# The rotary sum on GpSimd instead of VectorE, in a fused attention and mixture-of-experts kernel

**Profile.** How to read it: one execution, slowest core, us unless ns; L and a number is a source line. 1 busy time by engine, 2 the same in 40 slices (tenths; PEclk the granted TensorE clock), 3 DMA queues, 4 the chain that set the end, 5 groups by cost and what they waited for, 6 DMA issues and landing times. The chain is left out here.

```text
span 1540.5 us, 26455 instructions
## 1 busy us (share of the span) xinstructions
PE 1343.5 (87%) x7853; PEld 1170.8 (76%) x7853; DVE 1097.1 (71%) x2321; ACT 811.0 (53%) x1883; POOL 688.3 (45%) x737
## 2 busy tenths in 40 slices
PE   3899989998999899975235999979999999999996
PEld 3788868887888688863125999968888888888885
DVE  7688777886877688736524888878667776677665
ACT  3677666766766677634003778843334334333431
POOL 2455545554555455512775555566412322232221
PEclk8999999999999899997577999979999999999998
DMA  5200000000650000009323666663010111101003
GB/s 172 70 15 1 3 22 15 1 2 23 272 221 1 2 1 2 1 17 307 106 102 118 199 202 203 201 191 89 28 48 27 51 32 50 48 27 54 27 20 120
DMA packets 85572, 119.12 MB, mean 77 GB/s; under 512 B 7744, under 2 KB 67168, under 8 KB 85344
## 3 DMA queue, kind: packets, MB, share of 16 engines
q1 hardware_dynamic: 75872, 93.66, 19.1%
q0 software_dynamic: 7152, 22.03, 4.4%
q10 hardware_dynamic: 2448, 2.23, 0.4%
HBM read 64.80 MB, written 53.08 MB: 77 GB/s over the span
## 5 line engine op out<-in xcount | busy, mean ns | idle before, releaser
L933 POOL TENSOR_TENSOR gqa_prob<-gqa_prob,gqa_rinv 128x128 f32<-128x128 f32 (+3 forms) x260 | 213.6, 851 | 201.5 <-DVE gqa_rinv L1120 201.5
L459 POOL TENSOR_TENSOR lin_qn<-lin_q,lin_rn 128x512 f32<-128x512 f32 x64 | 75.4, 1179 | 300.4 <-DVE lin_rn L609 282.8
L985 ACT ACTIVATE gqa_prob<-ps,gqa_nmax 128x128 f32<-128x128 f32 (+3 forms) x260 | 133.8, 527 | 75.5 <-DVE gqa_nmax L1091 75.4
L926 POOL TENSOR_TENSOR gqa_t<-gqa_swap,sinr 128x512 f32<-128x512 f32 x80 | 104.6, 1308 | 110.9 <-ACT gqa_swap L972 110.9
L1091 DVE CUSTOM_DVE_ANT_0 ps<-ps,mask 128x128 f32<-128x128 f32 (+3 forms) x260 | 119.3, 516 | 8.4 <-PE ps L110 6.6
L108 PE MATMUL ps<-gqa_k_hi,gqa_q_hi 128*128 128x128 f32 (+3 forms) x260 | 89.9, 346 | 31.1 <-DVE gqa_q_lo L1114 14.5
L108 PE MATMUL ps<-lin_w_hi,lin_xT_hi 128*128 128x512 f32 x256 | 107.3, 419 | 7.9 <-DVE lin_w_lo L595 7.9
L1130 DVE TENSOR_TENSOR gqa_pT_lo<-ps,gqa_pT_hi 128x512 fp32r<-128x512 f32 (+1 forms) x198 | 105.8, 586 | 0.0
L109 PE MATMUL ps<-lin_w_lo,lin_xT_hi 128*128 128x512 f32 x256 | 104.2, 407 | 0.0
L110 PE MATMUL ps<-lin_w_hi,lin_xT_lo 128*128 128x512 f32 x256 | 103.6, 405 | 0.0
L601 DVE TENSOR_TENSOR lin_qk<-lin_q,lin_ksum 128x512 f32<-128x512 f32 x64 | 73.9, 1154 | 37.0 <-ACT lin_ksum L555 36.2
(11 more groups left out here) (319 smaller groups left out, 4578.2 us busy)
## 6 DMA issues: line engine op xcount, KB each, us to landing
expert_rows<-gqa_zero SPq DMA_DIRECT2D x35, 512.0 KB, 6.4
ex_rows<-expert_rows SPq DMA_DIRECT2D x70, 256.0 KB, 2.7
expert_out<-ex_y SPq DMA_DIRECT2D x68, 256.0 KB, 2.2
wd<-in_wed SPq DMA_DIRECT2D x4, 1024.0 KB, 10.6
moe_rows<-moe_sum ACTq DMA_DIRECT2D x17, 128.0 KB, 1.7
x<-in_x SPq DMA_DIRECT2D x4, 512.0 KB, 6.6
xn_rows<-xf SPq DMA_DIRECT2D x4, 512.0 KB, 2.9
gqa_raw<-in_wq SPq DMA_DIRECT2D x4, 512.0 KB, 4.5
```

The lines of the kernel that those rows point to most:

```text
L459: nc.gpsimd.tensor_tensor(qn[:, t, :].rearrange(each, h=GH), q[:, t, :].rearrange(each, h=GH), rn[:, t, :].unsqueeze(2).to_broadcast([P, G ...
L926: nc.gpsimd.tensor_tensor(t2[:, r % 2, :], swap[:, r % 2, :], sinr[:, batch * S:(batch + 1) * S], ALU.mult).then_inc(t2_done.sem, 1)
L933: last = nc.gpsimd.tensor_tensor(at, at, rinv[:, n % 2, i:i + 1].to_broadcast([P, (i + 1) * P]), ALU.mult)
L985: nc.scalar.activation(prob[:, n % 2, off[i]:off[i + 1]], score(n, i), ACT.Exp, bias=nmax[:, n % 2, i:i + 1], scale=-1.0, accum_out=rsum[: ...
```

**Old kernel.**

| view | value |
|---|---|
| median of the runs | 1541.27 us |
| span of the profiled execution | 1540.5 us |
| busy share of the span: PE, DVE, ACT, POOL | 87%, 71%, 53%, 45% |
| stretch 45 to 665 us, busy us of 620: PE, DVE, ACT, POOL | 584.08, 479.36, 425.29, 313.71 |
| granted TensorE clock in that stretch | 0.98 of full speed |

**Task.**

```python
# one of two branches on the same layer-normed x [4, 512, 256]; H=256, HQ=16, HKV=4, D=128
x = rmsnorm(hidden_states, ln1_w)
q = (x @ wq).reshape(B, S, HQ, D).transpose(0, 2, 1, 3)
k = (x @ wk).reshape(B, S, HKV, D).transpose(0, 2, 1, 3)
v = (x @ wv).reshape(B, S, HKV, D).transpose(0, 2, 1, 3)
q = q * cos + rotate_half(q) * sin        # the rotary embedding
k = k * cos + rotate_half(k) * sin
scores = jnp.einsum('bhqd,bhkd->bhqk', q, k) / jnp.sqrt(jnp.float32(D))   # k repeated per group
scores = jnp.where(causal, scores, jnp.float32(-1000000000.0))
attn = jax.nn.softmax(scores, axis=-1)
o = jnp.einsum('bhqk,bhkd->bhqd', attn, v).transpose(0, 2, 1, 3).reshape(B, S, HQ * D)
x = resid + o @ wo
...                                        # router, top 4 of 32 experts, shared expert
```

**Modification.** The sum of the two products is computed by GpSimd, right behind its own product with the sine and ahead of the scaling of the rows; VectorE's program no longer has it. Buffers, data types and waits are the same.

```diff
             @block.gpsimd
-                for st in (t2_done, prob_done):
+                for st in (t2_done, rot_done, prob_done):
                     st.start(pool)
...
+                def add(g, kind, n):
+                    r = rotation(kind, n)
+                    pool.wait_ge(*t1_done.of(g, r))
+                    pool.wait_ge(*t2_done.of(g, r))
+
+                    pool.wait_ge(*rot_lo.of(g, r - 2))
+                    nc.gpsimd.tensor_tensor(rot[:, r % 2, :], t1[:, r % 2, :], t2[:, r % 2, :], ALU.add).then_inc(rot_done.sem, 1)
...
                         if s % REP == 0:
                             turn(g, "k", s // REP)
+                            add(g, "k", s // REP)
                         if s == 0:
                             normalise_rows(g, -1)
                         turn(g, "q", s)
+                        add(g, "q", s)
                         if s > 0:
                             normalise_rows(g, s - 1)
...
             @block.vector
-                for st in (w_lo, wo_lo, t1_done, rot_done, rot_lo, v_lo, max_done, rinv_done, pT_lo, o_lo, x2_added):
+                for st in (w_lo, wo_lo, t1_done, rot_lo, v_lo, max_done, rinv_done, pT_lo, o_lo, x2_added):
...
-                def add(g, kind, n):
-                    r = rotation(kind, n)
-                    dve.wait_ge(*t1_done.of(g, r))
-                    dve.wait_ge(*t2_done.of(g, r))
-
-                    dve.wait_ge(*rot_lo.of(g, r - 2))
-                    nc.vector.tensor_tensor(rot[:, r % 2, :], t1[:, r % 2, :], t2[:, r % 2, :], ALU.add).then_inc(rot_done.sem, 1)
...
                             cosines(g, "k", 0)
                             transposed(g, -2)
-                            add(g, "k", 0)
                             values(g, 0)
                             low(g, "k", 0)
                             cosines(g, "q", 0)
-                            add(g, "q", 0)
                             low(g, "q", 0)
...
                             maxima(g, 0)
-                            add(g, "q", 1)
                             invert(g, 0)
...
                                 add_x2(g, s // REP - 1)
-                            if s % REP == 0:
-                                add(g, "k", s // REP)
-                            add(g, "q", s)
                             invert(g, s - 1)
```

**Predicted.** The prediction took VectorE to set the pace in the plain steps and TensorE to be continuous in the output-projection steps. About 30 steps at 0.7 us add 21 us to 1541 us, giving 1562 us, range 1551 to 1571 us.

**Outcome.** New time over old: 1.0094, so slower.

The changed kernel took 1556.34 us (median of 4 runs, 1550.84 to 1561.08) against 1541.66 us before (4 runs): 14.7 us slower, a ratio of 1.0094 with a 95% interval of 1.0064 to 1.0125. The profiled execution was the longest of its runs, 1561.08 us with a span of 1559.3 us.

What follows compares the result with a forecast made beforehand.

Steps and rivals of the forecast that it cites:

- the step that pays: Plain steps: VectorE sets the pace, period 6.89 us, idle only 0.61 us, so taking the sum off it frees no time.
- the chain: Plain steps, t1 to q_lo: grows by 0.62 us plus some 0.1 us, about 0.7 us, as GpSimd's sum is longer.
- 1.306 us assumed from the product: Sum on GpSimd: assumed to take as long as its product of the same shape, against 0.689 us on VectorE.
- one more hand-over: Between engines, on the way from t1 to q_lo: a guessed extra of some 0.1 us.
- the steps that give nothing back: Output-projection steps: q_lo comes about 1.3 us earlier, but TensorE is continuous there and gains nothing.
- The rival: Output-projection steps: VectorE bounds them too, 21 us come back, time stays at 1541 us; within half a per cent given 0.09.
- 0.7 us a step: Plain steps: each grows to about 7.6 us, since q_lo, o_lo and three pT_lo stand in order behind the chain.
- about 30 steps: Steps that pay: VectorE's 48 waits for q_hi, less 15 or 16 in output-projection steps.
- the k steps: Steps with a k projection: one sum hides and the other costs about nothing.
- 30 x 0.7 = 21 us: Grouped attention: total loss forecast, about 30 paying steps at 0.7 us each.
- The predicted 1562 us: Whole kernel: forecast time, range 1551 to 1571 us, chance of slower 0.86.

**Why the prediction was right in direction and range, and where its sum was off.**

**The main cause.** The kernel is slower because in the plain steps, those with neither a k projection nor an output projection, VectorE sets the pace and has nothing to do between the cosine product t1 and q_lo but wait. The sum sits in that wait, and on GpSimd it takes 1.284 us instead of 0.689 us. The plain period grew from 6.90 to 7.32 us; 24 such steps make 10.1 of the measured 14.7 us (9.9 to 19.3 us by the interval). With the sum on GpSimd in the plain steps alone, 32 of 80 sums, the plain period was 7.31 us and the kernel took 1557.12 us, 1.05% more than the kernel before, about as much as the full change (0.94%). With all sums left on GpSimd and VectorE's low part of the attention output, o_lo, put into the wait, the plain period fell to 6.74 us and the kernel to 1542.27 us, 0.22% above the kernel before.

**Right: the step that pays, and the chain.** The forecast was that the chain from t1 to q_lo grows by the difference of the two durations, 0.62 us. From t1's start to q_lo's start it went from 2.10 us (251.46 to 253.56) to 2.74 us (260.95 to 263.69), by 0.64 us. The start of it in the kernel before:

```profile
251.46 0.68 DVE L1074 TENSOR_TENSOR gqa_t<-ps,cosr 128x512 f32<-128x512 f32 x1
```

The sum itself took 1.284 us, a little less than the 1.306 us assumed from the product. The extra 0.1 us guessed for one more hand-over was too much; the chain shows about 0.05 us beyond the measured durations (1.284 - 0.689 = 0.595 us). In the Trainium skill, GPSIMD Engine Reference, section "Key points", VectorE is put at about twice GpSimd's speed in elementwise work. By that rule, the trace agrees: 1284 / 689 ns is 1.86.

**Right: the steps that give nothing back.** The forecast was that q_lo comes 1.3 us earlier in the output-projection steps and that this gains nothing, since TensorE is continuous there. VectorE's timeline in such a step, first in the kernel before and then in the changed one:

```profile
232.98 0.69 DVE L1100 TENSOR_TENSOR accT<-accT,ps 128x512 f32<-128x512 f32 x1 [2.03 <-PE ps L110]
...
234.97 0.99 DVE L1114 TENSOR_TENSOR gqa_q_lo<-gqa_rot,gqa_q_hi 128x512 fp32r<-128x512 f32 x1 [0.61 <-ACT gqa_q_hi L990]
```

```profile
242.50 0.69 DVE L1110 TENSOR_TENSOR accT<-accT,ps 128x512 f32<-128x512 f32 x1 [2.05 <-PE ps L110]
243.10 0.17 DVE L1122 RECIPROCAL gqa_rinv<-gqa_rsum 128x4 f32<-128x4 f32 x1
243.19 0.66 DVE L1116 TENSOR_TENSOR gqa_q_lo<-gqa_rot,gqa_q_hi 128x512 fp32r<-128x512 f32 x1
244.98 0.69 DVE L1126 TENSOR_TENSOR gqa_o_lo<-ps,gqa_o_hi 128x512 fp32r<-128x512 f32 x1 [1.14 <-ACT gqa_o_hi L1009]
```

q_lo starts 0.69 us after the accumulation's start; before it was 1.99 us (232.98 to 234.97), so it is 1.30 us earlier. VectorE then waits 1.14 us for the output's high part o_hi, which ScalarE itself awaited for 5.03 us from TensorE. This step, in batch 0, has a lower TensorE clock in the changed kernel; the next one, in batch 1, shows the same (q_lo 0.69 us behind the accumulation at 279.60, then a wait of 1.13 us). In batches 1 and 2 the period was 15.18 us and became 15.17 us. The rival, that VectorE bounds these steps and gives 21 us back, is refuted.

**Wrong: 0.7 us a step.** The step was taken to grow by as much as the chain. It grew by 0.42 us, because q_lo itself fell from 0.99 to 0.78 us. Before, q_lo started 0.53 us into GpSimd's scaling of the rows and was held up; now the sum delays the scaling, and q_lo meets it 0.74 us in. In the kernel before, the scaling on GpSimd and the o_lo that ran beside it on VectorE:

```profile
253.03 3.21 POOL L933 TENSOR_TENSOR gqa_prob<-gqa_prob,gqa_rinv 128x128 f32<-128x128 f32 x4 [1.88 <-DVE gqa_rinv L1120]
```

```profile
254.48 0.68 DVE L1124 TENSOR_TENSOR gqa_o_lo<-ps,gqa_o_hi 128x512 fp32r<-128x512 f32 x1
```

That this hold-up is real was shown in the kernel before: with the scaling made to wait for q_lo, q_lo took 0.69 us, the scaling 2.75 instead of 3.20 us, the plain period fell to 6.60 us and the kernel to 1528.62 us, from 1538.3 us in runs of the kernel before on the same chip. In the Trainium skill, SBUF — State Buffer, section "SBUF: two separate sides", GpSimd and a VectorE instruction with two inputs in SBUF lock one shared pair of ports, and whoever comes second waits. The trace agrees in who loses: q_lo has both inputs in SBUF and lost 0.30 us, while o_lo, with one input from PSUM, took 0.68 us beside the scaling.

**Wrong: about 30 steps.** Every step in which VectorE waited for q_hi and that has no output projection was counted. 24 pay the 0.42 us; the k steps within a key head pay nothing (7.24 us instead of 7.30). Steps 1 and 2 of each key head are plain too, but pay less: at the fourth key head step 1 took 5.86 us as before, and step 2 took 7.34 us instead of the 7.17 us that it took at the first two key heads before. Thus 30 x 0.7 = 21 us had both factors too large, against 10.1 us.

**Missing: the first step of a key head, the clock, and what stays open.** The predicted 1562 us ended 6 us off although the plain steps were overpriced by 11 us, because other losses stood in; that closeness is luck. The k steps were put at about nothing, but in the first step of the next key head the chain from t1 to q_lo lies open as well (2.71 us before and 3.33 us after, at the second key head). The three passages cost 1.7 us; with only the plain steps' sums on GpSimd they took 17.79 us, as before. Plain steps of batches 1 to 3, steps 2, passages and k steps give 10.1 + 0.7 + 1.7 - 0.7 = 11.8 us, so some 3 of the 14.7 us are left.

In the profile, the longest run, the first three steps of the first three key heads lost some 6 us more to TensorE's granted clock: at the first head, the output-projection step took 17.31 us at a mean clock of 0.90, a mixture of its two levels of 1.2 and 2.4 GHz, against 15.72 us at 1.00. Every profile has the low level inside the passages. In the first steps around and behind them it stands at one head of four before, at all four after, and at three with the sum back on VectorE in the plain steps alone. In 10 runs of that kernel the median clock was 0.9395, against 0.944 in 19 runs of the kernel before on the same chip, and of the 5.6 us that it lost only 1.7 us lie at the passages. Whether the change makes the low stretches more frequent, by longer pauses of TensorE ahead of them, was not tried and stays open.

**What to carry to other kernels.**

Before moving work off the busier engine, look at what that engine does right after it: if it waits for a result that depends on the moved work, the move frees nothing and the slower engine's extra time lengthens the wait (by 0.64 us here, of which 0.42 us reached the period). Other work put into that wait took 0.58 us off each plain step, but made the output-projection steps 0.58 us longer, so the kernel only came back to 0.22% above the one before. And read an instruction's spread before using its mean: q_lo's 0.69 to 0.99 us told of a meeting with GpSimd, and one more wait in GpSimd's program, which kept the two apart, brought 9.7 us.

**What was not expected of the hardware.**

GpSimd and VectorE held each other up for single instructions: a 128x512 subtraction with both inputs in SBUF took 0.69 us alone, 0.78 or 0.99 us when started 0.74 or 0.53 us into four GpSimd instructions, which themselves took 3.20 to 3.21 us together in place of 2.75 us. So a delay upstream can shorten an instruction downstream. The point of meeting is not the whole of it: in the k steps the same subtraction took 0.89 us when started 0.54 us into the scaling, and 0.69 us when started 0.75 us into it. Between engines, the next instruction started 0.03 to 0.16 us after the one it waited for had ended: ScalarE 0.03 us after GpSimd, GpSimd 0.08 and 0.16 us after VectorE.
